# Two graph layers on one core: o into two banks in turn, and the second residual half behind the subtractions

### Which function is being tuned?

```
# x: (32, 256, 256) f32, adj: (256, 256) f32, weights 256 x 256 f32
y   = einsum('nm,bmd->bnd', adj, x);  h = einsum('bnd,do->bno', y, weight) + bias
x1  = layernorm(x + h)
q, k, v = x1 @ Wq.T, x1 @ Wk.T, x1 @ Wv.T
rel = adj.T * einsum('bnd,bmd->bnm', q, k)
rel = rel / norm(rel, axis=2)
out = layernorm(x1 + einsum('bnm,bmd->bnd', rel, v))
```

### What was edited?

- The o products go to ps_o for even batches and to ps_x1T for odd ones (batches 1, B-2 and B-1 keep banks of their own), and an o product waits for the residual of the batch two before it instead of the one before.
- In VectorE's step the second half of residual_2 moves from before the block transpose to behind the three subtractions v_lo, y_lo, g_lo. The statistics of that batch follow it at the end of the step instead of coming at the start of the next. scale_2 moves behind the wait for st1, shift_2 behind scale_and_shift_1.
- TensorE's transposes of the last two batches go to ps_ssq and ps_y instead of ps_x1T; that of the last batch moves from between the halves of the last vr product to before the o product of the step before.

```diff
+            return ps_x1T if b.long_slot % 2 else ps_o        # o_half; b.last: ps_vr[:, t]
+        def x1T_bank(b):
+            if b.last:
+                return ps_y
+            return ps_ssq if b.b == SENT_END else ps_x1T
             def x1_transpose(b):
                 if b.bank_reused:
                     pe.wait_ge(x1T_l_ready, b.turned_uses)
+                if b.b == SENT_END:
+                    pe.wait_ge(ssq_halves, 2 * (b.b - 2))
+                if b.last:
+                    pe.wait_ge(yT_l_ready, B)
                 pe.wait_ge(x1_ready, b.b + 1)
-                transposed(ps_x1T, x1[b.long_slot]).then_inc(x1T_done, 1)
+                transposed(x1T_bank(b), x1[b.long_slot]).then_inc(x1T_done, 1)
...
             def sum_squares(b):
                 if b.bank_reused:
                     pe.wait_ge(ssq_halves, 2 * b.b)
+                if b.fixed and b.b == SENT_END - 2:
+                    await_x1T_lo(batch(SENT_END))
...
             def o_product(b):
                 elif b.bank_reused:
-                    pe.wait_ge(r2_halves, 2 * b.b)
+                    pe.wait_ge(r2_halves, 2 * b.b - 2)
...
             # TensorE's step
                 g_product(b1)
-                if b0.fixed and b0.b == SENT_END:
+                if b0.fixed and b0.b >= SENT_END:
                     x1_transpose(b0)
                 o_product(b2)
...
-            def between_halves():
-                x1_transpose(last)
-                sum_squares(batch(B - 3))
-            vr_product(batch(B - 2), between=between_halves)
+            vr_product(batch(B - 2), between=lambda: sum_squares(batch(B - 3)))
...
             # VectorE's step
             def step(b_next, b0, b1, b2, b3, b4):
-                statistics_2(b4)
                 if b1.fixed and b1.b == SENT_END:
                     x1T_lo(b1)
                 dve.wait_ge(st2_halves, 2 * b4.b + 2)
                 residual_1(b0)
                 variance_2(b4)
                 statistics_1(b0)
+                dve.wait_ge(st1_halves, 2 * b0.b + 2)
                 scale_2(b4)
-                dve.wait_ge(st1_halves, 2 * b0.b + 2)
-                shift_2(b4)
                 variance_1(b0)
                 pick_sums(b3)
                 scale_and_shift_1(b0)
+                shift_2(b4)
                 weigh(b2)
                 if b1.fixed and b1.b < SENT_FIRST:
                     x1T_lo(b1)
                 invert_norm(b3)
-                residual_2(b3)
+                await_o(b3)
+                residual_2_half(b3, 0)
                 if b0.sent:
                     transpose_blocks(b0)
                 v_lo(b2)
                 if b_next:
                     y_lo(b_next)
                 g_lo(b1)
+                residual_2_half(b3, 1)
+                statistics_2(b3)
...
             # before the first step, and behind the last
             y_lo(batch(5))
+            statistics_2(batch(1))
             g_lo(batch(3))
...
-            statistics_2(batch(B - 4))
             dve.wait_ge(st2_halves, 2 * (B - 4) + 2)
```

More of the change, by code:

```diff
@@ L159, in o_half @@
                 return ps_h
-            return ps_vr[:, t] if b.last else ps_o
+            if b.last:
+                return ps_vr[:, t]
+            return ps_x1T if b.long_slot % 2 else ps_o
[3 more added lines that the diff above has]
+            return ps_ssq if b.b == SENT_END else ps_x1T
         adj_loaded, w_loaded, bias_loaded = sem("adj_loaded"), sem("w_loaded"), sem("bias_loaded")
@@ L604, in x1T_hi @@
                     act.wait_ge(x1T_done, b.turned_uses + 1)
-                    nc.scalar.copy(x1T_h[b.slot][:], by_halves(ps_x1T)).then_inc(x1T_h_ready, 1)
+                    nc.scalar.copy(x1T_h[b.slot][:], by_halves(x1T_bank(b))).then_inc(x1T_h_ready, 1)
             def g_hi(b):
@@ L824, in x1T_lo @@
                     dve.wait_ge(vr_done, b.b - RING + 1)
-                lo_part(x1T_l[b.slot][:], by_halves(ps_x1T), x1T_h[b.slot][:]).then_inc(x1T_l_ready, 1)
+                lo_part(x1T_l[b.slot][:], by_halves(x1T_bank(b)), x1T_h[b.slot][:]).then_inc(x1T_l_ready, 1)
             def transpose_blocks(b):
@@ L870, in residual_2_half, with await_o @@
                                                x1[b.long_slot][:, t], ALU.mult, ALU.add).then_inc(r2_halves, 1)
-            def residual_2(b):
+            def await_o(b):
                 dve.wait_ge(o_done, b.b + 1)
@@ L877, in residual_2 @@
                     dve.wait_ge(x2_halves, 2 * (b.b - RING) + 2)
+            def residual_2(b):
+                await_o(b)
                 for t in range(T):
```

### Where does the old version spend its time?

The page is one execution under the profiler, slowest core; times in us unless marked ns, Lnnn a source line. Parts: engine busy times, 40 slices in busy tenths (PEclk is TensorE's granted clock), DMA queues, the critical chain, the costliest instruction groups (busy, mean ns, idle before and its releaser), DMA issues. The chain is left out here.

```text
span 310.5 us, 6933 instructions
## 1 busy us (share of the span) xinstructions
PE 299.3 (96%) x2072; PEld 276.4 (89%) x2072; DVE 258.6 (83%) x869; ACT 211.5 (68%) x479; POOL 200.0 (64%) x193
## 2 busy tenths in 40 slices
PE   8999999999999999999999999999999999999893
PEld 7999998989998998998898899898899989889792
DVE  2977779888899888889888889888888988888696
ACT  3566668566886576787666688666678866667661
POOL 2535566677667677767777766777686686755343
PEclk9999999999999999999999999999999999999997
DMA  6520002444223344233343422334432233331003
GB/s 199 165 61 3 14 21 70 135 138 136 85 89 131 106 135 137 80 110 118 101 138 135 135 78 91 128 108 135 135 123 88 98 118 120 103 102 37 34 28 109
DMA packets 27453, 31.69 MB, mean 102 GB/s; under 512 B 1952, under 2 KB 15904, under 8 KB 27424
## 3 DMA queue, kind: packets, MB, share of 16 engines
q1 hardware_dynamic: 27136, 31.07, 30.2%
q10 hardware_dynamic: 288, 0.26, 0.2%
HBM read 16.38 MB, written 14.94 MB: 101 GB/s over the span
## 5 line engine op out<-in xcount | busy, mean ns | idle before, releaser
L1120 POOL TENSOR_TENSOR s_l<-s,s_h 128x512 fp32r<-128x512 f32 x31 | 40.3, 1301 | 27.3 <-ACT s_h L629 27.3
L1142 POOL TENSOR_TENSOR x1T_l<-x1T,x1T_h 128x512 fp32r<-128x512 f32 x25 | 32.4, 1297 | 27.5 <-issue 18.4
L1096 POOL TENSOR_TENSOR x_l<-x_in,x_h 128x512 fp32r<-128x512 f32 x30 | 38.7, 1291 | 8.9 <-ACT x_h L572 5.8
L1102 POOL TENSOR_TENSOR xb<-x_in,bias_in 128x512 f32<-128x512 f32 x32 | 41.6, 1302 | 4.1 <-DMA bias_in<-in_L_gnn_bias_dram 2.3
L800 DVE TENSOR_TENSOR r<-ps_h,xb 128x512 f32<-128x512 f32 x32 | 22.1, 690 | 23.7 <-DVE st L883 21.9
L1134 POOL TENSOR_TENSOR fold_l<-fold,fold_h 128x256 fp32r<-128x256 f32 x30 | 22.2, 739 | 30.2 <-ACT fold_h L639 30.2
L657 ACT ACTIVATE std<-mv,eps 128x2 f32<-128x2 f32 x31 | 9.2, 296 | 43.2 <-DVE mv L892 43.2
L392 PE MATMUL ps_vr<-vg_h,x1T_h 128*128 128x512 f32 x120 | 37.9, 397 | 0.0
L398 PE MATMUL ps_vr<-vg_l,x1T_h 128*128 128x512 f32 x120 | 37.4, 393 | 0.0
L394 PE MATMUL ps_vr<-vg_h,x1T_l 128*128 128x512 f32 x120 | 37.4, 392 | 0.0
L592 ACT ACTIVATE x<-r,shift,rstd 128x256 f32<-128x256 f32 x64 | 35.0, 594 | 3.1 <-DVE shift L817 2.8
(11 more groups left out here) (187 smaller groups left out, 878.6 us busy)
## 6 DMA issues: line engine op xcount, KB each, us to landing
x_in<-in_x_dram SPq DMA_DIRECT2D x32, 256.0 KB, 3.1
out_dram<-x SPq DMA_DIRECT2D x31, 256.0 KB, 2.1
x_blocks_dram<-x_blocks SPq DMA_DIRECT2D x25, 256.0 KB, 2.0
x1T<-x_blocks_dram SPq DMA_DIRECT2D x25, 256.0 KB, 2.9
w_in<-in_L_gnn_weight_dram SPq DMA_DIRECT2D x1, 256.0 KB, 4.4
wq_in<-in_L_gnn_Wq_dram SPq DMA_DIRECT2D x1, 256.0 KB, 2.9
wk_in<-in_L_gnn_Wk_dram SPq DMA_DIRECT2D x1, 256.0 KB, 2.9
wv_in<-in_L_gnn_Wv_dram SPq DMA_DIRECT2D x1, 256.0 KB, 3.2
```

The source lines that it names most:

```text
L1096: nc.gpsimd.tensor_tensor(x_l[b.slot][:], x_in[b.slot][:], x_h[b.slot][:].bitcast(F32), ALU.subtract).then_inc(x_l_ready, 1)
L1102: nc.gpsimd.tensor_tensor(xb[b.slot][:], x_in[b.slot][:], bias_in[:].to_broadcast([P, T, D]), ALU.add).then_inc(xb_ready, 1)
L1120: nc.gpsimd.tensor_tensor(s_l[b.slot][:], s[b.slot][:], s_h[b.slot][:].bitcast(F32), ALU.subtract).then_inc(s_l_ready, 1)
L1142: nc.gpsimd.tensor_tensor(in_blocks(x1T_l[b.slot]), x1T[b.slot][:], in_blocks(x1T_h[b.slot]).bitcast(F32), ALU.subtract).then_inc(sent_x1T ...
```

### How fast was the old version?

| what | value |
|---|---|
| time, median of 3 runs (lowest to highest) | 313.97 us (312.77 to 314.06) |
| profiled execution: its time, its span | 312.44 us, 310.5 us |
| PE busy | 299.3 us, 96% |
| PEld busy | 276.4 us, 89% |
| DVE busy | 258.6 us, 83% |
| ACT busy | 211.5 us, 68% |
| POOL busy | 200.0 us, 64% |
| mean granted TensorE clock | 0.994 |
| DMA | 31.69 MB, mean 102 GB/s |

### What was expected?

TensorE was taken as the bound, waiting each step for VectorE's v_l. Steps were to give 7.0 us, the end about 0.4 us, and statistics might "give 0.3 us back"; forecast 307.0 us, range 305.3 to 310.8 us.

### What happened to the run time?

New time over old: 0.9726, so faster.

| | before | changed |
|---|---|---|
| time, median (lowest to highest) | 313.48 us (312.77 to 314.06, 4 runs) | 304.89 us (303.86 to 305.85, 4 runs) |
| ratio, 95% interval | | 0.9726 (0.9685 to 0.9767) |
| profiled execution: its time, its span | 312.44 us, 310.5 us | 303.86 us, 301.6 us |
| start to the h product of the first full step | 45.39 us | 45.17 us |
| the 26 steps, from that h product to the one of the last step | 238.72 us | 230.64 us |

The kernel is 2.7% faster, 8.6 us by the medians (the interval allows 7.3 to 9.9 us) and 9.0 us by the two spans (310.54 and 301.58 us to two decimals): 8.1 us in the steps, 0.7 us behind them, 0.2 us ahead of them. The profiled execution of the changed kernel was also the fastest of its four.

What follows compares the result with a forecast made beforehand.

Steps and rivals of the forecast that it cites:

- 25 times 0.28 us, 7.0 us: Repeated steps: removing TensorE's wait for v_l, 0.30 us a step without the longest, was to save 7.0 us.
- TensorE waits for v_l in each step: Second term of each o product: weight loads wait 8.5 us in 26 waits, as VectorE's queue delays v_l.
- v_l comes 0.35 to 0.4 us sooner: VectorE's step: moving one 0.44 us residual half brings v_l forward by slightly more than TensorE's 0.30 us wait.
- x1 limits the transpose: VectorE's block transpose can't move by all of 0.44 us, because x1 is complete only at 153.08.
- The statistics at the start: Start of the kernel: statistics now done earlier, before g's subtraction, "may give 0.3 us back".
- The end, "about 0.4 us": Kernel end: last transposes fit into a 0.91 us wait for v_h, leaving the place between halves; about 0.4 us more.
- The strongest way to no gain: Shorter steps: x1 later behind ScalarE's cast, v_l keeps its distance; about 313.5 us; chance of the same time 0.08.

### Why was the prediction wrong in its size and right in its mechanism?

The main cause of the 8.6 us: the second residual half, which VectorE did in front of the block transpose and of v_l, now comes behind the three subtractions. With that half alone put back the kernel took 312.2 us, as long as the kernel before beside it (312.5 us; ratio 0.9994, 0.9979 to 1.0008), against 304.9 us changed. TensorE's 26 waits for v_l were back as well.

The prediction was 307.0 us with a range of 305.3 to 310.8; the time was 304.89, 0.4 us under the range. The step that failed is the size of the main term, "25 times 0.28 us, 7.0 us": the steps gave 8.1 us. Point by point:

- **TensorE waits for v_l in each step, and v_l is late because of VectorE's queue: right.** The 26 waits of its weight loads (8.5 us) fell to 4 (1.1 us), and came back with the half.
- **v_l comes 0.35 to 0.4 us sooner: right.** It was 0.40 us between the changed kernel and the one with the half put back, and the plain steps went from about 9.10 to 8.77 us, TensorE's own work.
- **x1 limits the transpose: right as a warning, but the change itself lifted it.** With scale and shift of the second layernorm put back early, the transpose started 0.04 us behind x1; with them late, x1 came 0.34 us sooner and the residual half was the limit. Worth 0.06 us of v_l, nothing in most steps.
- **"25 times 0.28 us, 7.0 us": the term that was too small.** The 26 steps became 8.1 us shorter. First, the longest wait (1.0 us) was taken for one at the end and left out; the trace has it in the first full step, at 54.56 us, and that step went from 10.23 to 9.75 us, 0.48 us. With the half alone put back it took 10.13 us, so 0.38 of these are the half. The 0.1 us left is not the shift's (10.13 us too with both put back). Second, the other 25 steps gave 7.6 us (228.49 to 220.89 us), and all of it in 24 of them, since the last step had no such wait: 0.32 us each, not 0.28. A plain step gave 0.31 to 0.35 us where the timeline lists 0.27 to 0.30 us of waiting, because the matmuls behind the wait start slower by about 0.1 us. The eight steps in which v_l was still late (8.84 to 9.26 us) kept the gain from being larger.
- **The statistics at the start, "may give 0.3 us": at most 0.1 us.** Before the change, in the first full step, VectorE stood 0.80 us for the cast of g and did the statistics behind g's subtraction; now they come in that wait, and the subtraction is no later (0.85 and 0.86 us behind the h product):

```profile
46.24 0.69 DVE L786 TENSOR_TENSOR vg_l<-ps_g,vg_h 128x512 fp32r<-128x512 f32 x1 [0.80 <-ACT vg_h L611]
46.85 0.74 DVE L883 BATCH_NORM_STATS2 st<-r 128x6 f32<-128x256 f32 x2
```

With the half put back v_l came 0.08 us sooner in that step than before the change, 8.38 instead of 8.46 us behind the h product, which is about the 0.1 us left above. This is read from the traces; the statistics were not put back alone.

- **The end, "about 0.4 us": it gave 0.7 us.** With the transpose put back it lost 0.35 us; the other 0.3 us are the later shift's: even with the transpose put back, TensorE waited 0.59 us for the last step's v_h, where it had waited 0.91 us before. The prediction had not counted the shift there.
- **The sum itself.** The 307.0 us takes 7.0 us off 313.97; the step to 304.89 us is 9.1 us. The 2.1 us between them are 1.1 us in the steps, 0.7 us at the end, 0.2 us ahead of the steps and 0.1 us between the two traces (9.0 us) and the medians. The text also named 0.4 us for the end and 0.3 us for the statistics, and leaves open whether the 0.3 is a gain or a cost. As a gain all three terms make 306.3 us, so that 0.7 us of the miss is a sum that was not carried out; as a cost they make 306.9 us, about the figure given. By either reading the steps are the largest part of the miss. And some of it is the starting point: beside the experiments the kernel before took 312.5 us, not 313.97.
- **The strongest way to no gain, x1 late behind ScalarE's cast of a fetched block because the step is shorter, did not come about; only single steps have such a late x1.** One step of the changed kernel took 9.26 us; its rows (the cast of the fetched block by ScalarE and x1 behind it, GpSimd's subtraction, the transpose, TensorE's loads):

```profile
156.45 0.62 ACT L612 CAST x1T_h<-x1T 128x512 fp32r<-128x512 f32 x1 [0.75 <-PE ps_vr L410]
...
157.08 1.08 ACT L602 ACTIVATE x<-r,shift,rstd 128x256 f32<-128x256 f32 x2
157.21 1.30 POOL L1156 TENSOR_TENSOR x1T_l<-x1T,x1T_h 128x512 fp32r<-128x512 f32 x1 [1.27 <-DMA x1T<-x_blocks_dram]
...
158.30 1.12 DVE L842 STREAM_TRANSPOSE x_blocks<-x 128x512 f32<-128x512 f32 x1 [0.35 <-ACT x L602]
...
160.05 0.53 PEld L325 LDWEIGHTS ps_x1T<-v_l,s_h 128*128 128x128 f32 x4 [0.29 <-DVE v_l L796]
```

GpSimd's row names the fetch as what came last, and ScalarE's cast in the same step waits for the same tile; its row names a matmul instead. VectorE then waits 0.35 us for x1 and TensorE 0.29 us for v_l. That this was the fetch is read from the row, not tried. A late fetch doesn't need the shorter step: with both orders put back, one step took 9.68 us where the others took about 9.1, and in it ScalarE's cast of the fetched block waited 0.92 us for the fetch:

```profile
89.03 0.62 ACT L612 CAST x1T_h<-x1T 128x512 fp32r<-128x512 f32 x1 [0.92 <-DMA x1T<-x_blocks_dram]
```

It is the exception: 16 of the 26 steps of the changed kernel take 8.76 or 8.77 us.

### What carries over to other kernels?

When the bounding engine waits a little in every step, look at what stands in the releasing engine's queue ahead of the releasing instruction and has a later deadline. Moving such a piece behind it is worth the wait; how much sooner the release comes beyond that is only margin. What the piece reads must then live longer, here by a second bank. Count such waits where they stand in the timeline before leaving one out, and price a wait by the distance between steps with and without it rather than by the idle time in its row. Add up every term that the text has named, with its sign. A second move that brings another input forward may be worth nothing in the plain step and still pay at the end (0.3 us here).

### What did the runs show of the hardware that was not expected?

A wait in TensorE's stream cost more than the idle time in front of the weight load: with 0.30 us listed, the starts of the terms were 0.25 and 0.10 us further apart than unbroken (0.48 us), 0.35 us together. In the kernel with the half put back the loads and the matmuls behind the wait begin at the same time, 201.16; unbroken, the loads begin 0.12 us ahead (203.55 and 203.67). The Trainium skill ("TensorE: Matmul & The Clock Gate", section "Step-by-step: what each phase is for") tells of a queue that pulls weight loads ahead of matmuls in flight; the trace agrees: the loads are 0.12 us ahead in the unbroken stream. A wait took that lead away once; behind the next term's loads (201.62, its matmuls 201.74) it is back. And the matmuls' own list of waits had 1.7 us in 5 for v_l before the change where the loads' list had 8.5 us in 26: for these short pauses the second was the one to read.
